# A four-layer GNN on one core: the gathered rows of the edge layer go to SBUF by ScalarE, and DMA transfers get 128 or 120 lanes

## The chip, the cores and the metric

The kernel runs on one core of one Trainium2 chip. The metric is the device time of one execution in microseconds; lower is better. The time before is the median of three runs.

## The reference

A graph has 3125 nodes with 96 features and 53125 edges, sorted by destination, self loops included. Four networks follow each other, each behind a layer norm with ReLU and with a residual: three GCN layers, a message layer with an MLP on every edge, graph attention, and SAGE.

```
h = jnp.maximum(_layernorm(x, axis=-1), 0.0)
x = x + _L0_gnn_ref(h, edge_index, ...)      # 3 GCN layers: segment_sum(norm * (h @ W.T)[row], col)
h = jnp.maximum(_layernorm(x, axis=-1), 0.0)
x = x + _L1_gnn_ref(h, edge_index, edge_attr, ...)
...
def _L1_gnn_ref(x, edge_index, edge_attr, ...):
    node_feat = _mlp(x, W_node, ...)             # relu(x @ W + b), then a batch norm
    edge_feat = _mlp(edge_attr, W_edge, ...)
    row, col = (edge_index[0], edge_index[1])
    message = jnp.concatenate([x[row], x[col], edge_feat], axis=1)
    message = _mlp(message, W_msg, ...)
    agg = jax.ops.segment_sum(message, col, num_segments=node_feat.shape[0])
    return agg + node_feat
```

The edge layer is this message layer: for each edge the source node's part `x[row] @ W` (called P, `src_part` in DRAM), the destination node's part (Q, `dst_part`), and four edge attributes, then ReLU, sums for the batch norm over all edges, and a sum per destination node.

## The kernel before

**Layout.** Nodes lie on P = 125 lanes in B = 25 blocks. The edges are cut into 125 runs of T = 425, one per lane. The other networks multiply with a dense matrix of edge counts, 3125 by 3125, which lies in SBUF as `counts_T` and is made at the start in 157 windows (NWIN) by one-hot matmuls (L1269) of hots that VectorE writes (L669, L670). For each node block ScalarE also counts, over the runs, how many edges lie below it (`count_row`, L1613, a "run row"); GpSimd gathers for that from `dst_runs` (L509). Each third window has one such row, 50 in all. Six of the 25 blocks' counts (the lent counts, CT_dram) go to DRAM while SBUF is needed for other things, and come back later.

**Edge attributes' sums.** Between the matmuls of the GCN layers TensorE works through 26 groups of edge attributes (L1310), which SP loads (L384) as TensorE gets through them, between stores of lent counts and of zeros (L397, to `dst_part_at_first_edge`).

**The edge layer's loop.** 85 chunks of G = 5 edges per lane (`edge_step`, `traffic` and their fellows, by a loop over pairs of four chunks in hardware registers). Each engine has its own instruction stream and waits on semaphores. For chunk i:

- GpSimd gathers source parts by indirect DMA (L548), one DMA for each of the chunk's edges per lane: five for the first five chunks (BY_PE = 5), four after, where the fifth edge's row (index G-1) is made by TensorE.
- TensorE adds into PSUM (`psR`) the products of the destination's first edge and of ScalarE's features (L1450), and in the place G-1 also the gathered row, by a matmul with the identity of `by_pe` (L1454). It makes the attributes' products of chunk i+1 (L1441), and then a share of the gather: in a group of four chunks, `gather_share` goes over 25 node blocks in shares of 7, 6, 6 and 6; each block has two matmuls (L1477, L1478) of P's halves by a one-hot matrix of 500 source indices. Last come the batch norm's sums over chunk i-1 (`add_squares`, L1469).
- VectorE writes the hots (L942), each for one node block, for the share of the next chunk. After them it copies row G-1 from PSUM to Z (L979, which counts up `last_rows`), waits for the gathered rows, adds `psR` to the other four (L981), does five scan steps of two instructions (L952, L966) that carry the destination's part and the running sum along the lane, and adds (L990, which counts up `z_ready`).
- ScalarE copies features (L1698); in a group's last chunk it copies the 500 gathered rows from PSUM, scaled, to `by_pe` (L1709; it waits for the group's last gather matmul); then it does ReLU (L1711, waits for z_ready) and squares (L1714).
- SP loads `edge_attr` (L418) and the destination's rows (Dr, L428), stores running sums (SO to S_dram, L433) and loads source indices (`src_32`, L437).

Behind the loop SP brings back the node part (NF), whose batch norm VectorE does (L863), and GpSimd gathers the running sums at each node's last edge (L559).

In `edge_step` of VectorE before:

```
                else:
                    dve.tensor_copy(z[:, G - 1, :], psR[c % 2][:, G - 1, :]).then_inc(last_rows, 1)
                    dve.wait_ge(rows_here[slot], gathers_upto(it, c))
                    dve.tensor_tensor(z[:, 0:G - 1, :], psR[c % 2][:, 0:G - 1, :], z[:, 0:G - 1, :], ALU.add).then_inc(src_in, 1)
                    dve.wait_ge(last_rows, i - (BY_PE - 1))
```

Of the kernel before, what the change touches and what calls it, by code (L numbers as in the profile page):

```python
# [23 lines left out]
P = 125  # L24
B = N // P
# [38 lines left out]
BY_DVE = 3  # L64


def build_program(nc, x, dst_tiles, src_tiles, dst_lanes, dst_runs, src_runs, src_last_steps, edge_attr_T, weights_T,
# [3 lines left out]
    with ctx:  # L71
# [41 lines left out]
        ROWS = sb("node_row_params", [P, 4, D], fp32)  # L113
# [10 lines left out]
        zeros = sb("zeros", [P, ZW], fp32)  # L124
# [45 lines left out]
        SO, Dr = (take(P, 2 * G * D).rearrange("p (s k c) -> p s k c", s=2, k=G) for _ in range(2))  # L170
# [21 lines left out]
        NF = CT_words[:, NWORDS - B * D:].rearrange("p (b c) -> p b c", c=D)  # L192
        by_pe = take(D, 500)
        src_32 = take(P, 500).bitcast(i32)
# [163 lines left out]
        def _(sp):  # L358
# [11 lines left out]
            sp.dma_start(X[:, :, :], x.rearrange("(b p) c -> p b c", p=P)).then_inc(ld_x, 16)  # L370
            for k, row in enumerate((11, 12, 13, 4)):
                sp.dma_start(ROWS[:, k, :], bias_rows[row:row + 1, :].to_broadcast([P, D])).then_inc(ld_p, 16)
# [7 lines left out]
            for i, (e0, tiles, n) in enumerate(STAT_GROUPS):  # L380
# [4 lines left out]
                if i in LENT_AT:  # L385
                    if i == 1:
                        sp.wait_ge(ct_done, 1)
                    for b in LENT_AT[i]:
                        sp.dma_start(CT_dram[:, b, :], CT_lent[:, b, :]).then_inc(ct_stored, 16)
                if i == 3:  # L390
                    sp.wait_ge(hT_psum, NG)
                    sp.dma_start(X[:, :, :], x.rearrange("(b p) c -> p b c", p=P)).then_inc(ld_x, 16)
# [12 lines left out]
            for k in range(4):  # L405
                sp.dma_start(ROWS[:, k, :], bias_rows[14 + k:15 + k, :].to_broadcast([P, D])).then_inc(ld_p, 16)
            sp.dma_start(dst_sb, dst_runs).then_inc(ld_dst, 16)
            sp.wait_ge(pq_ready, 1)
            sp.dma_start(Q_dram.rearrange("(b p) c -> p b c", p=P), H).then_inc(q_stored, 16)
            sp.wait_ge(pq_ready, 2)  # L410
            sp.dma_start(P_dram.rearrange("(b p) c -> p b c", p=P), Y).then_inc(p_stored, 16)
            sp.wait_ge(ea_ones, 1)
            sp.dma_start(src_idx, src_runs).then_inc(ld_idx, 16)
# [6 lines left out]
            def load_dst(it, c):  # L420
# [7 lines left out]
                sp.dma_start(Dr[:, slot, :, :], F_runs[:, bass.ds(i * G, G), :]).then_inc(ld_d[slot], 16)  # L428

            def store(it, c):  # L430
                i = it * 4 + c
                sp.wait_ge(s_step, i * G + G)
                sp.dma_start(S_runs[:, bass.ds(i * G, G), :], SO[:, c % 2, :, :]).then_inc(st_s[c % 2], 16)  # L433

            def load_src(g):
                reach(sp, src_read, g)
                sp.dma_start(src_32, src_last_steps[:, bass.ds(g * (4 * P) + BY_PE * P, 4 * P)].to_broadcast([P, 4 * P])).then_inc(src_loaded, 16)  # L437
# [16 lines left out]
            sp.dma_start(NF_dram.rearrange("(b p) c -> p b c", p=P), NF).then_inc(nf_stored, 16)  # L454
            load_dst(0, 0)
            sp.wait_ge(nf_stored, 16)
# [7 lines left out]
            sp.dma_start(NF, NF_dram.rearrange("(b p) c -> p b c", p=P)).then_inc(nf_back, 16)  # L464
            sp.wait_ge(node_part_done, 1)
            for b in range(2):
                sp.dma_start(CT_lent[:, b, :], CT_dram[:, b, :]).then_inc(ct_back, 16)

            sp.wait_ge(layer_done, 2)
            for k, row in enumerate((18, 19, 20, 9)):  # L470
                sp.dma_start(ROWS[:, k, :], bias_rows[row:row + 1, :].to_broadcast([P, D])).then_inc(ld_p, 16)
# [1352 lines left out]
```

## Time and profile before

| | before |
|---|---|
| runs | 1718.58, 1722.52, 1726.98 us; median 1722.52 |
| profiled execution | 1727.18 us |
| span of its trace | 1725.3 us |
| instructions | 24977 |
| mean granted TensorE clock | 0.870 |
| TensorE (PE) busy | 1351.9 us (78%) |
| VectorE (DVE) busy | 1259.4 us (73%) |
| ScalarE (ACT) busy | 760.4 us (44%) |
| GpSimd (POOL) busy | 825.8 us (48%) |

The span is the time between the first and the last instruction of the profiled execution. Busy times are shares of it over stages that differ much: about 40 to 240 us make the counts, 250 to 520 us are the GCN layers, 715 to 1225 us the edge layer's loop, and attention and SAGE follow. Where one engine's busy share is high, that tells who may pace a stage; who does is told by the waits.

How to read rows: in the stretches, a row has the window in us, its length, then for each engine busy time and count of instructions (PE, PEld for weight loads, DVE, ACT, POOL), the granted TensorE clock (1.00 is 2.4 GHz, 0.50 is 1.2 GHz), the DMA share (how much of the core's 16 DMA engines is busy) and GB/s. In the page's groups a row has line, engine and operation, out<-in, count, then busy time and mean ns, then the idle time ahead and what ended most of it. In the waits a row has who waited for whom, us in total, times, and the longest. In the rows in order of time: start, duration, engine, line, operation, out<-in with shapes, how many were joined, and in brackets the idle time ahead and what ended it. SPq is SP's own queue.

### The profile page before, as it was taken

How to read it: one execution, taken by the hardware profiler on the slowest of the kernel's cores; microseconds unless marked ns; L12 is line 12 of the kernel's file. 1: busy time of each engine (PE TensorE's matmuls, PEld its weight loads, DVE VectorE, ACT ScalarE, POOL GpSimd, SP SyncE). 2: the span in 40 equal slices, each digit the busy share in tenths (PEclk: the TensorE clock that was granted, in tenths of full speed). 3: DMA queues.
4: the chain of work that ended last, by engine and by line, in shares of the span. 5: the costliest groups of instructions: out<-in, count | busy, mean ns of one | idle time of the engine just before them, and what ended most of it. 6: DMA issues, size and time to landing. Idle time of an engine off the chain costs nothing.

```text
span 1725.3 us, 24977 instructions
## 1 busy us (share of the span) xinstructions
PE 1351.9 (78%) x6709; PEld 842.9 (49%) x6709; DVE 1259.4 (73%) x3812; ACT 760.4 (44%) x1398; POOL 825.8 (48%) x658
## 2 busy tenths in 40 slices
PE   5556666788999965899999999999622578788593
PEld 4233333444555555567767676677422322222352
DVE  8799999513232162689998998998578999996635
ACT  0588888443444420233333333333101679888110
POOL 2532322000000038888888888888552478888001
PEclk9798889898999975899999999999556589899797
DMA  2111111233322114344444444444311000000001
GB/s 51 35 46 45 46 46 36 85 112 115 102 96 82 43 39 112 96 123 117 118 122 119 118 119 122 120 119 122 90 55 76 0 1 1 1 0 1 3 1 28
DMA packets 103788, 119.06 MB, mean 69 GB/s; under 512 B 54124, under 2 KB 95909, under 8 KB 103710
## 3 DMA queue, kind: packets, MB, share of 16 engines
q1 hardware_dynamic: 70366, 87.98, 16.2%
q0 software_dynamic: 33344, 30.15, 8.0%
q8 instruction: 36, 0.59, 0.1%
q14 instruction: 42, 0.34, 0.1%
HBM read 66.11 MB, written 51.49 MB: 68 GB/s over the span
## 4 chain that ended last, share of the span: by engine, by line
DVE 38%; PE 21%; DMA 15%; issue 10%; POOL 9%; ACT 4%; SPq 2%; DVEq 1%; ACTq 0%; POOLq 0%
PE PS L1321 10%; POOL arena L548 8%; DMA arena<-src_part,counts_T 7%; DVE arena L670 7%; DVE arena L669 6%; DVE PS L1104 4%; DMA running_sums<-arena 3%; DVE arena L1125 3%; DVE arena L966 3%; PE PS L1359 2%; DMA dst_part_at_first_edge<-zeros 2%; ACT arena L1741 2%; DVE arena L952 2%; DVE arena L942 1%; POOL dst_part_at_first_edge L531 1%
## 5 line engine op out<-in xcount | busy, mean ns | idle before, releaser
L548 POOL DMA_INDIRECT arena<-src_part,counts_T x345 | 437.6, 1268 | 105.2 <-issue 77.2
L1269 PE MATMUL PS<-arena 125*125 125x500 f16 x588 | 167.9, 446 | 98.9 <-DVE arena L670 75.6
L577 POOL TENSOR_TENSOR arena<-arena 125x500 f32<-125x500 f32 (+1 forms) x175 | 196.5, 1153 | 91.3 <-ACT arena L1741 90.4
L1321 PE MATMUL PS<-counts_T,arena 125*96 125x500 f16 (+1 forms) x1050 | 218.7, 365 | 6.7 <-DVE arena L774 6.7
L1548 PE MATMUL PS<-arena 125*97 125x500 f32 (+1 forms) x350 | 179.1, 617 | 41.3 <-DVE arena L1125 35.3
L670 DVE TENSOR_SCALAR arena<-arena 125x500 f16<-125x500 int16 x588 | 206.1, 351 | 0.0
L1269 PEld LDWEIGHTS PS<-arena 125*125 125x125 bf16 x588 | 93.2, 161 | 173.6 <-issue 148.4
L1321 PEld LDWEIGHTS PS<-counts_T,arena 125*96 125x96 f16 x1050 | 120.7, 127 | 108.6 <-issue 37.8
L1711 ACT ACTIVATE arena<-arena 125x480 f32<-125x480 f32 x85 | 51.4, 605 | 270.1 <-DVE arena L990 270.0
L509 POOL DMA_INDIRECT arena<-dst_runs,row_of x50 | 88.0, 1760 | 170.3 <-ACT arena L1613 159.2
L1477 PE MATMUL PS<-arena,counts_T 125*96 125x500 f16 x380 | 151.5, 399 | 19.2 <-DVE arena L942 19.2
L669 DVE TENSOR_SCALAR arena<-arena 125x125 bf16<-125x125 int16 x588 | 156.8, 267 | 10.4 <-PE PS L1269 10.2
L806 DVE TENSOR_TENSOR arena<-PS,arena 125x384 f32<-125x384 f32 (+1 forms) x21 | 10.8, 515 | 206.4 <-PE PS L1332 206.4
L523 POOL TENSOR_TENSOR arena<-X,lnm 125x480 f32<-125x480 f32 x5 | 4.9, 989 | 306.5 <-DVE lnm L840 306.5
L1478 PE MATMUL PS<-arena,counts_T 125*96 125x500 f16 x380 | 147.7, 389 | 0.0
L952 DVE SCALAR_TENSOR_TENSOR arena<-arena 125x96 f32<-125x96 f32 x424 | 134.6, 318 | 1.5 <-DMA arena<-dst_part_at_first_edge 1.2
L966 DVE SCALAR_TENSOR_TENSOR arena<-arena 125x96 f32<-125x96 f32 x424 | 133.8, 316 | 0.8 <-ACT arena L1711 0.7
L1450 PEld LDWEIGHTS PS<-W,counts_T 96*125 96x125 f32 x850 | 111.3, 197 | 39.4 <-issue 35.6
L1548 PEld LDWEIGHTS PS<-arena 125*97 125x97 f32 x350 | 52.6, 186 | 154.5 <-DVE arena L1125 136.3
L942 DVE TENSOR_SCALAR arena<-counts_T,node_id 125x500 f16<-125x500 int16 x380 | 123.7, 390 | 2.4
L1741 ACT ACTIVATE arena<-arena 125x500 f32<-125x500 f32 (+1 forms) x175 | 115.9, 663 | 14.8 <-PE PS L1548 14.6
L1125 DVE SCALAR_TENSOR_TENSOR arena<-PS,counts_T 125x500 f32<-125x500 f32 (+1 forms) x175 | 108.2, 622 | 18.7 <-ACT PS L1749 18.2
(343 smaller groups left out, 2597.5 us busy)
## 6 DMA issues: line engine op xcount, KB each, us to landing
dst_part_at_first_edge<-zeros SPq DMA_DIRECT2D x120, 166.0 KB
arena<-dst_part_at_first_edge SPq DMA_DIRECT2D x85, 234.4 KB
running_sums<-arena SPq DMA_DIRECT2D x85, 234.4 KB
arena<-src_part,counts_T POOLq DMA_INDIRECT x345, 4.5
counts_T<-src_last_steps SPq DMA_DIRECT2D x21, 244.1 KB
lent_counts<-counts_T SPq DMA_DIRECT2D x6, 762.9 KB
counts_T<-lent_counts SPq DMA_DIRECT2D x6, 762.9 KB
X<-x SPq DMA_DIRECT2D x2, 1171.9 KB
```

Of the source, the lines that this page charges most:

```text
L548: pool.indirect_dma_start(out=Z[:, slot, k, :], out_offset=None, in_=P_dram, in_offset=bass.IndirectOffsetOnAxis(ap=src_idx[:, i * G + k:i ...
L577: pool.tensor_tensor(v, v, dst_rows[:, k % 2, 0, 0:nn], ALU.add).then_inc(att_added, 1)
L669: dve.tensor_scalar(onehotL[:, r, :], iota_w[:, 0:P], keyL[:, s:s + 1], None, ALU.is_equal)
L670: dve.tensor_scalar(onehotR[r], iota_w[:, :], keyR[:, s:s + 1], None, ALU.is_equal).then_inc(onehots, 1)
L952: dve.scalar_tensor_tensor(QB[:, slot, k, :], prev, same[:, bass.ds(i * G + k, 1)], Dr[:, slot, k, :], ALU.mult, ALU.add).then_inc(q_step, 1)
L966: dve.scalar_tensor_tensor(SO[:, slot, k, :], prev, same[:, bass.ds(i * G + k, 1)], y, ALU.mult, ALU.add).then_inc(s_step, 1)
L1125: dve.scalar_tensor_tensor(att[:, j % SLOTS, 0:nn], EXPS[j % ESLOTS][:, 0:nn], WEIGHT_BOUND, CT[:, i, n0:n0 + nn], ALU.min, ALU.mult).then ...
L1269: pe.matmul(PS[0:P, bass.ds(regs[j], B * W)], onehotL[:, hot(s), :], onehotR[hot(s)], start=False, stop=True, skip_group_check=True).then_ ...
L1321: last = pe.matmul(PS[0:D, 512 * (k % 2):512 * (k % 2) + nn], SPL[:, s, b, :] if isinstance(b, int) else SPL[:, s, bass.ds(b, 1), :].rearr ...
L1477: pe.matmul(gathered, PH[:, 0, b, :], src_hot[hot_slot(q, b)], start=b == 0, stop=False)
L1548: pe.matmul(PSO[k % 2][:, 0:nn], HS[:, i, :], att[:, j % SLOTS, 0:nn], start=i == 0, stop=i == B - 1).then_inc(att_psum, 1)
L1741: act.activation(att[:, j % SLOTS, 0:nn], dst_rows[:, k % 2, 1, 0:nn], ACT.Abs, bias=a_src_abs[:, i:i + 1]).then_inc(abs_done, 1)
```

## The change

Three parts. First, ScalarE copies row G-1 of each chunk with a gathered row from PSUM to Z, and VectorE's copy goes; the wait for `last_rows` moves ahead of VectorE's add. Second, transfers of 125 lanes become transfers of 128 lanes where both sides can be padded (the zeros, Dr, the stored sums, the source indices, the row parameters), and elsewhere two transfers, of lanes 0 to 119 and of lanes 120 to 124 (x, P, Q, the node part, lent counts, run tables, the output); the counts of the semaphores double there. VectorE clears lanes 96 to 127 of the sums' tile once, and waits for the last stored sums ahead of the node part's batch norm. Third, ScalarE's run rows begin at window 14 in place of window 2, and from window 137 on stand in two windows of three; the square root for x stands in window 97 in place of 87.

```diff
+LANES = (slice(0, 120), slice(120, 125))
+FULL = 128
+ROWS_FROM, ROWS_DENSE = 14, 137
...
-        F_dram = nc.dram_tensor("dst_part_at_first_edge", [E, D], fp32).ap()
-        S_dram = nc.dram_tensor("running_sums", [E, D], fp32).ap()
+        F_dram = nc.dram_tensor("dst_part_at_first_edge", [FULL * T, D], fp32).ap()
+        S_dram = nc.dram_tensor("running_sums", [FULL * T, D], fp32).ap()
...
                     for b in LENT_AT[i]:
-                        sp.dma_start(CT_dram[:, b, :], CT_lent[:, b, :]).then_inc(ct_stored, 16)
+                        for lanes in LANES:
+                            sp.dma_start(CT_dram[lanes, b, :], CT_lent[lanes, b, :]).then_inc(ct_stored, 16)
...
-                        sp.dma_start(F_dram.rearrange("(p j) c -> p (j c)", p=P)[:, w0:w0 + ZW], zeros[:, :]).then_inc(d_zero[t], 16)
+                        sp.dma_start(F_dram.rearrange("(p j) c -> p (j c)", p=FULL)[:, w0:w0 + ZW], zeros[:, :]).then_inc(d_zero[t], 16)
...
-                sp.dma_start(Dr[:, slot, :, :], F_runs[:, bass.ds(i * G, G), :]).then_inc(ld_d[slot], 16)
+                sp.dma_start(Dr_all[:, slot, :, :], F_runs[:, bass.ds(i * G, G), :]).then_inc(ld_d[slot], 16)
...
-                sp.dma_start(S_runs[:, bass.ds(i * G, G), :], SO[:, c % 2, :, :]).then_inc(st_s[c % 2], 16)
+                sp.dma_start(S_runs[:, bass.ds(i * G, G), :], SO_all[:, c % 2, :, :]).then_inc(st_s[c % 2], 16)
...
-            sp.dma_start(NF, NF_dram.rearrange("(b p) c -> p b c", p=P)).then_inc(nf_back, 16)
+            for lanes in LANES:
+                sp.dma_start(NF[lanes], NF_dram.rearrange("(b p) c -> p b c", p=P)[lanes]).then_inc(nf_back, 16)
...
-                sp.dma_start(out.rearrange("(b p) c -> p b c", p=P)[:, G * g:G * g + G, :], X[:, G * g:G * g + G, :]
-                             ).then_inc(stored, 16)
-            sp.wait_ge(stored, 16 * NG)
+                for lanes in LANES:
+                    sp.dma_start(out.rearrange("(b p) c -> p b c", p=P)[lanes, G * g:G * g + G, :], X[lanes, G * g:G * g + G, :]
+                                 ).then_inc(stored, 16)
+            sp.wait_ge(stored, 32 * NG)
...
+            link(dve.memset(SO_all[96:FULL], 0.0))
...
-                    dve.tensor_copy(z[:, G - 1, :], psR[c % 2][:, G - 1, :]).then_inc(last_rows, 1)
                     dve.wait_ge(rows_here[slot], gathers_upto(it, c))
+                    dve.wait_ge(last_rows, i - (BY_PE - 1))
                     dve.tensor_tensor(z[:, 0:G - 1, :], psR[c % 2][:, 0:G - 1, :], z[:, 0:G - 1, :], ALU.add).then_inc(src_in, 1)
-                    dve.wait_ge(last_rows, i - (BY_PE - 1))
...
+            dve.wait_ge(st_s[0], 16 * (NCH // 2 + 1))
...
-                if w % 3 == 2 and w // 3 < 2 * B:
-                    count_row(w // 3)
-                elif w < 3 * B:
+                if n_rows < 2 * B and w >= ROWS_FROM and (w % 3 == 2 or w >= ROWS_DENSE and w % 3 == 0):
+                    count_row(n_rows)
+                    n_rows += 1
+                elif w < 3 * B and w % 3 < 2:
...
                     act.activation(by_pe, gathered, ACT.Copy, scale=p_scales[0:D, 1:2]).then_inc(by_pe_ready, 1)
+                if not isinstance(i, int) or i >= BY_PE:
+                    act.wait_ge(rpart_psum, i + 1)
+                    act.wait_ge(s_step, (i - 3) * G)
+                    act.activation(Z[:, c % 4, G - 1, :], psR[c % 2][:, G - 1, :], ACT.Copy).then_inc(last_rows, 1)
                 act.wait_ge(z_ready, i + 1)
```

**The order on ScalarE.** The rows are a chunk with the group's last share, in the loop's body. Before, the scaled copy of the gathered rows is followed by the ReLU (waits z_ready) and the squares:

```order
L1698 ACTIVATE counts_T<-PS 96x625 [waits rpart_psum,pre_psum]
L1707 ISA
L1709 ACTIVATE counts_T<-PS,p_scales 96x500 [waits rpart_psum,src_hots_used]
L1711 ACTIVATE arena<-arena 125x480 [waits z_ready]
L1714 ACTIVATE arena<-arena 125x480 [waits sq_summed,y_done]
```

Now the copy of row G-1 (125x96, L1736) stands between the scaled copy and the ReLU:

```order
L1721 ACTIVATE counts_T<-PS 96x625 [waits rpart_psum,pre_psum]
L1730 ISA
L1732 ACTIVATE counts_T<-PS,p_scales 96x500 [waits rpart_psum,src_hots_used]
L1735 REGISTER_ALU [waits rpart_psum]
L1736 ACTIVATE arena<-PS 125x96 [waits s_step]
L1738 ACTIVATE arena<-arena 125x480 [waits z_ready]
L1741 ACTIVATE arena<-arena 125x480 [waits sq_summed,y_done]
```

In a chunk without the last share, L1732 is absent and L1736 follows the features (L1721).

**The order on VectorE.** The rows are the same chunk, from the last add of the chunk ahead (L990) to the first scan step's wait. Before, the copy L979 stands between the six hots and the add L981, and `last_rows` is waited for behind the add:

```order
L990 TENSOR_TENSOR arena<-arena 125x480 [waits src_in,q_step]
L296 REGISTER_ALU
L942 TENSOR_SCALAR arena<-counts_T,node_id 125x500 [waits src_hots_used]
L942 TENSOR_SCALAR arena<-counts_T,node_id 125x500 x2
L942 TENSOR_SCALAR counts_T<-counts_T,node_id 125x500 x3
L974 REGISTER_ALU
L979 COPY arena<-PS 125x96 [waits rpart_psum]
L980 ISA
L981 TENSOR_TENSOR arena<-PS,arena 125x384 [waits rows_here0]
L983 ISA [waits last_rows]
L951 REGISTER_ALU [waits ld_d0]
```

Now the copy is gone and the add L1001 waits for both:

```order
L1009 TENSOR_TENSOR arena<-arena 125x480 [waits src_in,q_step]
L303 REGISTER_ALU
L962 TENSOR_SCALAR arena<-counts_T,node_id 125x500 [waits src_hots_used]
L962 TENSOR_SCALAR arena<-counts_T,node_id 125x500 x2
L962 TENSOR_SCALAR counts_T<-counts_T,node_id 125x500 x3
L994 REGISTER_ALU
L999 ISA [waits rpart_psum]
L1001 TENSOR_TENSOR arena<-PS,arena 125x384 [waits last_rows,rows_here0]
L1002 ISA
L971 REGISTER_ALU [waits ld_d0]
```

TensorE's order is the same as before, and GpSimd's too, but for the larger DRAM tiles and the doubled semaphore counts.

## Rows read from the trace of the kernel before

**Rows 1.** Stretches: weight loads, feature stretch, edge loop.

```profile
4.00:8.00 4.00, 0.00 (x0) 0.00 (x0) 3.62 (x9) 0.00 (x0) 2.25 (x8) 1.00 0.50 122
435.00:510.00 75.00, 75.00 (x412) 41.73 (x412) 15.18 (x26) 38.52 (x42) 0.00 (x0) 1.00 0.32 104
715.00:1225.00 510.00, 497.61 (x2874) 355.72 (x2874) 450.80 (x1557) 164.44 (x262) 405.57 (x321) 0.96 0.44 118
```

**Rows 2.** The page's group of gathers, and waits from 720 to 1225 us.

```profile
L548 POOL DMA_INDIRECT arena<-src_part,counts_T x345 | 437.6, 1268 | 105.2 <-issue 77.2
...
DVE arena L981 <- DMA arena<-src_part,counts_T: 51.6, 49, 2.4
...
PE PS L1477 <- DVE arena L942: 6.0, 9, 1.3
```

**Rows 3.** VectorE in order of time, one chunk with the last share.

```profile
820.25 0.25 DVE L979 COPY arena<-PS 125x96 f32<-125x96 f32 x1
822.10 0.56 DVE L981 TENSOR_TENSOR arena<-PS,arena 125x384 f32<-125x384 f32 x1 [1.59 <-DMA arena<-src_part,counts_T]
...
826.03 2.10 DVE L942 TENSOR_SCALAR arena<-counts_T,node_id 125x500 f16<-125x500 int16 x7
```

**Rows 4.** ScalarE in order of time: a small copy, and three scaled copies.

```profile
602.51 0.27 ACT L1607 ACTIVATE arena<-PS 96x125 f32<-96x125 f32 x1 [3.07 <-PE PS L1321]
...
774.29 0.67 ACT L1709 ACTIVATE counts_T<-PS,p_scales 96x500 f32<-96x500 f32 x1 [1.98 <-PE PS L1478]
...
823.09 0.67 ACT L1709 ACTIVATE counts_T<-PS,p_scales 96x500 f32<-96x500 f32 x1 [1.98 <-PE PS L1478]
...
1198.52 0.67 ACT L1709 ACTIVATE counts_T<-PS,p_scales 96x500 f32<-96x500 f32 x1 [1.98 <-PE PS L1478]
```

**Rows 5.** TensorE in order of time, around the shares of one group.

```profile
798.49 0.97 PE L1469 MATMUL PS<-arena,ones 125*125 125x480 f32 x2
...
822.89 0.97 PE L1469 MATMUL PS<-arena,ones 125*125 125x480 f32 x2
...
826.44 0.41 PE L1477 MATMUL PS<-arena,counts_T 125*96 125x500 f16 x1
...
829.43 0.97 PE L1469 MATMUL PS<-arena,ones 125*125 125x480 f32 x2
```

**Rows 6.** TensorE in order of time behind a wait, and that stretch's clock.

```profile
751.43 0.52 PE L1477 MATMUL PS<-arena,counts_T 125*96 125x500 f16 x1 [1.28 <-DVE arena L942]
...
756.11 0.97 PE L1469 MATMUL PS<-arena,ones 125*125 125x480 f32 x2
...
753.00:755.00 2.00, 2.00 (x6) 1.01 (x5) 2.00 (x9) 0.00 (x0) 1.69 (x2) 0.50 0.48 113
```

**Rows 7.** ScalarE's first run row, and a wait of 38 to 90 us.

```profile
62.10 0.65 ACT L1613 ACTIVATE arena<-arena 125x425 int32<-125x425 int32 x1 [15.60 <-DMA arena<-dst_runs,row_of]
...
DVE arena L669 <- PE PS L1269: 9.9, 3, 7.5
```

**Rows 8.** TensorE in order of time, GCN layers 0 and 1.

```profile
323.76 6.25 PE L1321 MATMUL PS<-counts_T,arena 125*96 125x500 f16 x18 [2.13 <-DVE arena L774]
...
377.81 2.00 PE L1310 MATMUL PS<-arena,eW 5*96 5x500 f32 x8 [5.25 <-DMA arena<-edge_attr_T]
...
422.50 0.46 PE L1332 MATMUL PS<-weights,arena 96*125 96x96 f32 x2 [0.36 <-ACT arena L1607]
...
428.09 6.96 PE L1321 MATMUL PS<-counts_T,arena 125*96 125x500 f16 x18 [2.37 <-DVE arena L774]
...
513.25 0.46 PE L1332 MATMUL PS<-weights,arena 96*125 96x96 f32 x2 [0.36 <-ACT arena L1607]
```

**Rows 9.** Behind the loop: VectorE, GpSimd, and SP's wait at the end.

```profile
1248.90 4.16 DVE L863 TENSOR_REDUCE bn_rows<-counts_T 125x96 f32<-125x2400 f32 x1 [5.63 <-DMA counts_T<-node_part]
...
1233.33 1.30 POOL L559 DMA_INDIRECT arena<-running_sums,row_of  x1 [4.34 <-DMA running_sums<-arena]
...
SPq L71 <- DMA out<-X: 5.5, 1, 5.5
```

More of the change, by code:

```diff
@@ L123, in build_program @@
         ecols = sb("ecols", [D, 6], fp32)
-        zeros = sb("zeros", [P, ZW], fp32)
+        zeros = sb("zeros", [FULL, ZW], fp32)
         esum = sb("esum", [D, 2, len(STAT_GROUPS)], fp32)
@@ L169, in build_program @@
         squares = take(P, G * P)
-        SO, Dr = (take(P, 2 * G * D).rearrange("p (s k c) -> p s k c", s=2, k=G) for _ in range(2))
+        SO_all, Dr_all = (take(FULL, 2 * G * D).rearrange("p (s k c) -> p s k c", s=2, k=G) for _ in range(2))
+        SO, Dr = SO_all[0:P], Dr_all[0:P]
         same = take(P, T)
@@ L191, in build_program @@
         src_idx = take(P, T).bitcast(i32)
-        NF = CT_words[:, NWORDS - B * D:].rearrange("p (b c) -> p b c", c=D)
+        NF = CT_words[0:P, NWORDS - B * D:].rearrange("p (b c) -> p b c", c=D)
         by_pe = take(D, 500)
-        src_32 = take(P, 500).bitcast(i32)
+        src_32_all = take(FULL, 500).bitcast(i32)
+        src_32 = src_32_all[0:P, :]
         src_16 = take(P, 250).bitcast(i16)
@@ L369, in _ @@
             sp.wait_ge(runs_below_sum, 1)
-            sp.dma_start(X[:, :, :], x.rearrange("(b p) c -> p b c", p=P)).then_inc(ld_x, 16)
+            for lanes in LANES:
+                sp.dma_start(X[lanes, :, :], x.rearrange("(b p) c -> p b c", p=P)[lanes]).then_inc(ld_x, 16)
             for k, row in enumerate((11, 12, 13, 4)):
-                sp.dma_start(ROWS[:, k, :], bias_rows[row:row + 1, :].to_broadcast([P, D])).then_inc(ld_p, 16)
+                sp.dma_start(ROWS_all[:, k, :], bias_rows[row:row + 1, :].to_broadcast([FULL, D])).then_inc(ld_p, 16)
             for t in range(4):
@@ L405, in _ @@
             for k in range(4):
[L406 to L407 removed]
+                sp.dma_start(ROWS_all[:, k, :], bias_rows[14 + k:15 + k, :].to_broadcast([FULL, D])).then_inc(ld_p, 16)
+            for lanes in LANES:
+                sp.dma_start(dst_sb[lanes], dst_runs[lanes]).then_inc(ld_dst, 16)
             sp.wait_ge(pq_ready, 1)
[L409 removed]
+            for lanes in LANES:
+                sp.dma_start(Q_dram.rearrange("(b p) c -> p b c", p=P)[lanes], H[lanes]).then_inc(q_stored, 16)
             sp.wait_ge(pq_ready, 2)
[L411 removed]
+            for lanes in LANES:
+                sp.dma_start(P_dram.rearrange("(b p) c -> p b c", p=P)[lanes], Y[lanes]).then_inc(p_stored, 16)
             sp.wait_ge(ea_ones, 1)
[L413 removed]
+            for lanes in LANES:
+                sp.dma_start(src_idx[lanes], src_runs[lanes]).then_inc(ld_idx, 16)
             def load_attr(it, c):
@@ L453, in _ @@
             sp.wait_ge(prod_used, EDGE_PRODUCTS + 3 * NG + 1)
-            sp.dma_start(NF_dram.rearrange("(b p) c -> p b c", p=P), NF).then_inc(nf_stored, 16)
+            for lanes in LANES:
+                sp.dma_start(NF_dram.rearrange("(b p) c -> p b c", p=P)[lanes], NF[lanes]).then_inc(nf_stored, 16)
             load_dst(0, 0)
-            sp.wait_ge(nf_stored, 16)
+            sp.wait_ge(nf_stored, 32)
             load_src(0)
@@ L1639, in _ @@
             steps = act.alloc_register("steps_upto")
+            n_rows = 0
             for w in range(NWIN):
```

53 lines of the change are left out of this document (30 added, 23 removed).

## The prediction

> **What bounds the kernel now.** I read three views in this order. First the stretches [rows 1]: the edge layer's loop (715 to 1225 us) is the largest part and no engine dominates it: TensorE is busy 498 of its 510 us, VectorE 451, GpSimd 406. Second, who waits for whom there [rows 2]. GpSimd's gathers last 1.268 us and each has 0.305 us of idle ahead of it (105.2 us over 345), nearly all of it put down to issue: GpSimd is never held up, and 16 gathers (four chunks) cost it 25.2 us. VectorE waits 49 times, 51.6 us in all, for gathered rows. TensorE waits for VectorE only nine times, 6.0 us. So GpSimd and TensorE pace the loop together and VectorE has the slack. Third, one group of four chunks in order of time. From one scaled copy of the gathered rows (L1709) to the next is the length of a group: (1198.52 - 774.29) / 17 = 24.95 us [rows 4]. The undisturbed group from 798.49 to 822.89 takes 24.40 [rows 5], in which TensorE shows no wait of its own.
>
> Elsewhere wide transfers are the slow thing. The feature stretch moves 104 GB/s at a DMA share of 0.32, which is 5 of 16 engines, while the weight loads at the start, 96 lanes each, reach 0.50 [rows 1]: lane counts differ in how many engines they use.
>
> **The rows by ScalarE.** VectorE loses an 0.25 us copy per chunk [rows 3], 80 times, some 20 us; it has slack at that place (the copy is followed by the wait for the gather), so this gives nothing to the loop. ScalarE gains an activation of 125x96 from PSUM, priced by a similar one at 0.27 us [rows 4]. What matters is where it stands. ScalarE works in order, and VectorE's add (L981 before) now also waits for last_rows, so everything ahead of the copy on ScalarE is ahead of the add, and behind the add wait VectorE's ten scan steps, z_ready, and the next hots, for which TensorE waits.
>
> In the chunk with the last share the copy stands behind the scaled copy, which waits for TensorE's last gather matmul of the group. Now the add starts at 822.10 [rows 3], before those matmuls end, and the scaled copy starts at 823.09 after 1.98 us of idle [rows 4]. After the change: 823.09, plus 0.58 until the next activation can start (0.67 less the overlap of neighbours), plus 0.27, plus 0.04 for the semaphore: the add starts at 823.98, 1.9 us later. From the add to the next group's first hot is 826.03 - 822.10 = 3.93 [rows 3], and TensorE's first gather matmul follows 0.41 later [rows 3, 5]. So TensorE starts at 828.3 where it started at 826.44 with next to no idle. It has nothing else to do there: its next work is that share. Idle per group 2.0 us (an estimate; 2.4 where the first hot takes longer). In the other three chunks the copy stands only behind ScalarE's features, TensorE has a chunk of work queued, and I count nothing.
>
> The loop then is a closed ring: last gather matmul, scaled copy, copy, add, scan, first hot, and TensorE's 24.4 us of work. Period 24.4 + 2.0 = 26.4 against 24.95. GpSimd's 25.2 fits inside. Nineteen such chunks give 18 periods: +26 us. Ahead of them (chunks 0 to 7) and in the last four chunks, which have no hots, I count nothing.
>
> **The clock.** TensorE's clock can fall behind such an idle. At 751.43 it had idled 1.28 us, and the share with seven hots then lasted to 756.11, 4.68 us, in place of the 3.0 that separate 826.44 and 829.43; the granted clock was 0.50, which is 1.2 GHz in place of 2.4 [rows 5, 6]. Price 1.6 us. Of the nine short idles [rows 2] not all can have had this at a mean clock of 0.96 [rows 1]; the new one is longer than each of them and comes in every group. I take two of three groups: 12 x 1.6 = +19. Bounds: 0 and +29.
>
> **Run rows later.** ScalarE stands at its first run row for 15.60 us until 62.10, and VectorE's hots then wait 9.9 us in three waits for TensorE [rows 7]. This stretch belongs to VectorE, so the 9.9 is on the path. With the first row at window 14 ScalarE has twelve more windows of its other work before it needs the landing, which covers most or all of the 15.6. At the end rows come in two of three windows, and each needs its gather two rows earlier: perhaps 1 us late. Sum -9, bounds 0 and -9.9. The same rows end at the same window (149) as before.
>
> **Wide transfers.** Layer 0 of the first network runs from 323.76 to 422.50 and layer 1 from 428.09 to 513.25: 98.7 against 85.2, with the same matmuls. The difference is waits for edge attributes (5.25 at 377.81 and smaller ones) and slower matmuls behind them [rows 8]; the attribute loads stand on SP behind the zeros and the stored counts. If the wide ones take 15 or 16 engines this goes: -13. Bounds 0 and -13.6. Behind the loop VectorE waits 5.63 for the node part, GpSimd 4.34 for the last stored sums, and the two chains meet at the block sums: -5. At the end SP waits for the last output; three times the engines save about half: -2.5. Bounds for both together 0 and -11 [rows 9]. In the loop stores and loads leave the engines sooner, but gathers issue at GpSimd's pace, and after the change the ring above waits for no DMA: nothing.
>
> The Trainium skill, DMA: Bandwidth & Descriptors, section on why a DMA increments its semaphore by 16, says that a direct copy uses the largest number of engines up to 16 that divides its outer dimension: 5 for 125 lanes, 15 for 120, 16 for 128. The trace's 0.32 agrees for 125; no row shows 120 or 128. Its rules for kernel authors also advise against splitting one transfer over disjoint partitions, since both halves share engines; by that alone the split transfers would gain nothing and the time would be some 7 us longer than my sum.
>
> The 32 lanes of SO cleared by VectorE are 960 elements each; the add's 0.56 us for 384 [rows 3] makes that 1.4 us at most. It stands ahead of the loop, where VectorE goes on to wait for the first gathered rows and GpSimd's scatters run on untouched: nothing. If that cover were gone it would cost 1.4 us. The extra issues on SP lie beside its long waits.
>
> **Sum**, against the profiled execution's 1727.2 us: -9 - 13 - 5 - 2.5 + 26 + 19 = +15.5, so 1742.7. That execution is 4.7 above the median of the timed runs, so on their scale 1738.
>
> **Rivals.** (B) The ring holds but the clock does not fall: +26 - 29.5 = -3.5, 1719. For it: nine idles of 6.0 us in all left the loop's mean clock at 0.96 [rows 1, 2], so not each of them cost much; against it: the one of 1.28 did [rows 6].
> (C) Faster. The ring never closes because the loop can hide the later add: TensorE's idle before the seven hots stays under 0.55 us (24.95 - 24.40), the point from which the loop grows. Then only the gains count: 1722.5 - 29.5 = 1693, and if quicker landings also bring every group to 24.40, 1683. For it: VectorE waits for DMA at this very add now, and it lacks four copies; against it: the scaled copy starts later than the add in nearly all groups, and in-order ScalarE can't go round it.
> (D) The transfers don't speed up: the five-lane rests go to the same five engines, or memory is the limit. Only -9 is left: 1722.5 - 9 + 45 = 1758. Against it: the 0.50 of the weight loads.
>
> **Chances.** My forecast (A, ring and clock) 0.47, B 0.17, C 0.24, D 0.12. A's own range is 1726 to 1758 (clock from few groups to all, idle 2.0 to 2.4). The range that holds 8 in 10 must reach into C and to D: 1694 to 1758. A measurement here can tell about 0.5%, 8.6 us: slower is A and D, 0.59; same is B, 0.17; faster is C, 0.24.
>
> **What would show each step.** Ring: VectorE's add waits for ScalarE about 1 to 3 us once per four chunks, TensorE waits for the hots 18 times about 2 us, scaled copies 26.4 us apart or more, and GpSimd begins to wait for the scan. Clock: granted clock under 0.96 over the loop. Run rows: no 15.6 us wait of ScalarE, no 7.5 us wait of VectorE. Transfers: DMA share above 0.32 in the feature stretch, layer 0 as long as layer 1, no wait for the node part. I am wrong if the scaled copies stay 25 us apart, or if the loop's gathers stay the pace.

## The result: slower by 2.8%, and the profile after

The changed kernel takes 1772.75 us (median of 4 runs, 1772.2 to 1775.17) against 1723.86 us of the kernel before: the ratio is 1.028 with an interval of 1.0256 to 1.0306. The forecast was 1738 us in a range of 1694 to 1758. The direction was right, the size was a third of the true one, and the time lies 15 us outside the range.

The page of the kernel after: the span, two engines' busy times, and the groups of the gathers, of the first of the two gather matmuls, and of VectorE's add. GpSimd's gathers answer to the first of [rows 2]: their idle grew from 105.2 to 175.7 us, and what ends the largest part of it (86.6 us) is no longer their own issue but VectorE's scan. The last line shows the new wait: VectorE stands 143 us ahead of its add, 141 of them for ScalarE's copy.

```profile
span 1770.6 us, 25127 instructions
...
PE 1378.6 (78%) x6709; PEld 852.3 (48%) x6709; DVE 1246.0 (70%) x3733; ACT 772.7 (44%) x1478; POOL 840.1 (47%) x658
...
L567 POOL DMA_INDIRECT arena<-src_part,counts_T x345 | 435.0, 1261 | 175.7 <-DVE arena L986 86.6
...
L1497 PE MATMUL PS<-arena,counts_T 125*96 125x500 f16 x380 | 174.2, 459 | 55.7 <-DVE arena L962 55.7
...
L1001 DVE TENSOR_TENSOR arena<-PS,arena 125x384 f32<-125x384 f32 x80 | 44.4, 555 | 143.1 <-ACT arena L1736 141.4
```

Where the 45.3 us between the two spans went, from the same instructions in both traces:

| stretch | before | after | difference |
|---|---|---|---|
| start to the last matmul of the counts | 304.9 | 306.2 | +1.3 |
| to the last feature matmul of GCN layer 2 | 298.1 | 282.1 | -16.0 |
| to the first scaled copy of the loop | 118.5 | 115.1 | -3.4 |
| first to last scaled copy, 19 groups | 477.0 | 551.0 | +74.0 |
| to the node part's first reduction | 50.4 | 46.9 | -3.5 |
| to the end | 476.4 | 469.3 | -7.1 |

So the loop lost 74 us and everything else gained 29. A group of four chunks takes 29.0 us on the mean (551.0 / 19) against 25.1 before. The trace in order of time, one group of the kernel after. First ScalarE:

```profile
1050.78 0.67 ACT L1732 ACTIVATE counts_T<-PS,p_scales 96x500 f32<-96x500 f32 x1 [1.98 <-PE PS L1498]
1051.35 0.24 ACT L1736 ACTIVATE arena<-PS 125x96 f32<-125x96 f32 x1
1055.16 0.60 ACT L1738 ACTIVATE arena<-arena 125x480 f32<-125x480 f32 x1 [3.57 <-DVE arena L1009]
```

Then VectorE, which stands 3.47 us ahead of the add and then writes the seven hots:

```profile
1051.69 0.56 DVE L1001 TENSOR_TENSOR arena<-PS,arena 125x384 f32<-125x384 f32 x1 [3.47 <-ACT arena L1736]
1054.48 0.65 DVE L1009 TENSOR_TENSOR arena<-arena 125x480 f32<-125x480 f32 x1
...
1055.58 2.48 DVE L962 TENSOR_SCALAR arena<-counts_T,node_id 125x500 f16<-125x500 int16 x7
```

And TensorE, which has done its attribute matmuls (L1461), idles 2.29 us for the first hot and then takes 5.83 us for the share of seven, where [rows 5] had 2.99. The hots come in time (all seven take 2.48 us); it is the granted clock that is at 0.50 in the share (second fence, columns as in [rows 1]):

```profile
1052.76 1.31 PE L1461 MATMUL PS<-counts_T,eW 5*96 5x125 f32 x10
1056.35 0.65 PE L1497 MATMUL PS<-arena,counts_T 125*96 125x500 f16 x1 [2.29 <-DVE arena L962]
...
1062.18 0.97 PE L1489 MATMUL PS<-arena,ones 125*125 125x480 f32 x2
```

```profile
1057.00:1059.00 2.00, 2.00 (x7) 0.93 (x6) 2.00 (x8) 0.20 (x2) 1.70 (x2) 0.50 0.70 231
...
715.00:1225.00 510.00, 471.69 (x2593) 327.31 (x2592) 385.37 (x1308) 155.40 (x301) 358.62 (x289) 0.92 0.39 107
```

The second of these rows is the stretch of the loop in [rows 1]: its mean clock is 0.92, where it was 0.96.

This is the ring of the prediction, link by link: scaled copy, copy, add, scan, hot, TensorE. It holds in all 19 groups: the idle ahead of the first hot is 2.33 us on the mean (1.92 to 3.57) against 0.27 before. The share of seven then takes 4.7 and 5.8 us in turn, 5.21 on the mean against 3.34. All of TensorE's waits for hots, not the first hot's alone, were 0.32 us a group before. So (2.33 - 0.32) of idle and (5.21 - 3.34) of slow shares make 3.88 us a group, times 19 is 73.7 of the 74.0.

### The profile page after: what moved, and what is told of

It reads as the page before. It is cut to its first block, busy times and chain, and to the rows that moved or that the text cites. A ratio compares the mean times of both kernels' runs of the same rounds, so it can differ in the third digit from the quotient of the medians.

```text
span 1770.6 us, 25127 instructions
## 1 busy us (share of the span) xinstructions
PE 1378.6 (78%) x6709; PEld 852.3 (48%) x6709; DVE 1246.0 (70%) x3733; ACT 772.7 (44%) x1478; POOL 840.1 (47%) x658
## 4 chain that ended last, share of the span: by engine, by line
PE 50%; DVE 35%; issue 6%; ACT 3%; DMA 3%; POOL 2%; DVEq 0%; ACTq 0%; SPq 0%
PE PS L1341 12%; PE PS L1497 8%; PE PS L1498 7%; DVE arena L689 7%; DVE PS L1124 5%; DVE arena L688 5%; PE PS L1461 4%; DVE arena L1145 4%; PE PS L1470 4%; PE PS L1489 3%; DMA arena<-dst_runs,row_of 2%; PE PS L1379 2%; POOL arena L567 2%; PE PS L1319 2%; PE PS L1330 2%
## 5 line engine op out<-in xcount | busy, mean ns | idle before, releaser
L567 POOL DMA_INDIRECT arena<-src_part,counts_T x345 | 435.0, 1261 | 175.7 <-DVE arena L986 86.6
L1289 PE MATMUL PS<-arena 125*125 125x500 f16 x588 | 168.8, 449 | 99.4 <-DVE arena L689 68.0
L1341 PE MATMUL PS<-counts_T,arena 125*96 125x500 f16 (+1 forms) x1050 | 213.7, 360 | 6.7 <-DVE arena L793 6.7
L1497 PE MATMUL PS<-arena,counts_T 125*96 125x500 f16 x380 | 174.2, 459 | 55.7 <-DVE arena L962 55.7
L528 POOL DMA_INDIRECT arena<-dst_runs,row_of x50 | 106.5, 2131 | 160.7 <-ACT arena L1633 149.3
L1289 PEld LDWEIGHTS PS<-arena 125*125 125x125 bf16 x588 | 94.0, 162 | 174.0 <-issue 149.3
L1498 PE MATMUL PS<-arena,counts_T 125*96 125x500 f16 x380 | 169.3, 446 | 0.0
L1001 DVE TENSOR_TENSOR arena<-PS,arena 125x384 f32<-125x384 f32 x80 | 44.4, 555 | 143.1 <-ACT arena L1736 141.4
```

The costliest lines, as they stand in the source:

```text
L567: pool.indirect_dma_start(out=Z[:, slot, k, :], out_offset=None, in_=P_dram, in_offset=bass.IndirectOffsetOnAxis(ap=src_idx[:, i * G + k:i ...
L1289: pe.matmul(PS[0:P, bass.ds(regs[j], B * W)], onehotL[:, hot(s), :], onehotR[hot(s)], start=False, stop=True, skip_group_check=True).then_ ...
L1341: last = pe.matmul(PS[0:D, 512 * (k % 2):512 * (k % 2) + nn], SPL[:, s, b, :] if isinstance(b, int) else SPL[:, s, bass.ds(b, 1), :].rearr ...
L1497: pe.matmul(gathered, PH[:, 0, b, :], src_hot[hot_slot(q, b)], start=b == 0, stop=False)
L1498: pe.matmul(gathered, PH[:, 1, b, :], src_hot[hot_slot(q, b)], start=False, stop=b == B - 1).then_inc(src_hots_used, 1)
```

## The experiments

Each ran beside the kernel before on the same chip.

### Which part costs, and which wait

**The copy alone.** The kernel before with the first part of the change and nothing else:

```diff
-                    dve.tensor_copy(z[:, G - 1, :], psR[c % 2][:, G - 1, :]).then_inc(last_rows, 1)
                     dve.wait_ge(rows_here[slot], gathers_upto(it, c))
+                    dve.wait_ge(last_rows, i - (BY_PE - 1))
                     dve.tensor_tensor(z[:, 0:G - 1, :], psR[c % 2][:, 0:G - 1, :], z[:, 0:G - 1, :], ALU.add).then_inc(src_in, 1)
-                    dve.wait_ge(last_rows, i - (BY_PE - 1))
...
+                if not isinstance(i, int) or i >= BY_PE:
+                    act.wait_ge(rpart_psum, i + 1)
+                    act.wait_ge(s_step, (i - 3) * G)
+                    act.activation(Z[:, c % 4, G - 1, :], psR[c % 2][:, G - 1, :], ACT.Copy).then_inc(last_rows, 1)
                 act.wait_ge(z_ready, i + 1)
```

> The kernel before with the first part alone: ScalarE copies row G-1 behind the scaled copy, VectorE's add waits for it; transfers and run rows as before. Theory 1 (the late copy alone costs the loop its 74 us: 29.0 in place of 25.1 us a group, 2.3 of idle before the seven hots and 1.9 of clock): 1798 us, ratio 1.043, groups 29.0 us apart. Theory 2 (the wide transfers share in it, because the padded loads and stores of the loop collide with the gathers): groups under 28 us, ratio under 1.035.

Measured: 1798.44 us, ratio 1.0432 (1.0389 to 1.0475). Groups take 28.8 us on the mean, in turn 28.4 and 29.6 as in the changed kernel. The first part makes the loop's loss by itself; theory 2 falls.

**The rest alone.** The changed kernel with VectorE's copy and its order of waits put back (the same lines the other way round).

> The changed kernel with VectorE's copy put back: wide transfers and later run rows alone. Theory 1: groups 25.1 us as before, and what the other stages gained stays (1.3 lost in the counts, 16 gained in the GCN layers, about 4 ahead of and 3.5 behind the loop, 7 in attention and at the end): 1696 us, ratio 0.984. Theory 2 (wide transfers slow the loop): groups above 26 us, 1713 us or more.

Measured: 1701.26 us, ratio 0.9874 (0.9841 to 0.9908). Groups are 25.25 us, where they were 25.11. The time is 5 us above the expected 1696, where from was not looked into; the two parts add up to the change: 1.0432 and 0.9874 multiply to 1.030.

**The wait behind the scan.** The changed kernel, with one wait moved. The first add reads and writes the rows 0 to G-2 alone; row G-1 is first read by the chunk's last add.

```diff
-                    dve.wait_ge(last_rows, i - (BY_PE - 1))
                     dve.tensor_tensor(z[:, 0:G - 1, :], psR[c % 2][:, 0:G - 1, :], z[:, 0:G - 1, :], ALU.add).then_inc(src_in, 1)
...
                 dve.wait_ge(src_in, i + 1)
+                if not isinstance(i, int) or i >= BY_PE:
+                    dve.wait_ge(last_rows, i - (BY_PE - 1))
                 dve.tensor_tensor(z, z, QB[:, c % 2, :, :], ALU.add).then_inc(z_ready, 1)
```

> The changed kernel, but VectorE waits for last_rows ahead of its last add of the chunk, behind the scan, and no longer ahead of the first add, which does not touch row G-1. Theory 1 (only the add's wait closes the ring): the copy ends at the latest 1.9 us behind the add's old start and the scan lasts 2.3, so nothing waits: groups 24.4 to 25.1 us, 1682 to 1696 us, ratio 0.976 to 0.984, no idle of TensorE above 1.3 us, no share of seven hots above 4.7. Theory 3 (ScalarE as a whole has become too full or too late for its order, whichever instruction waits): groups stay above 27 us.

Measured: 1696.99 us, ratio 0.9853 (0.9819 to 0.9887). 16 of 19 groups take exactly 24.40 us and the mean is 24.85, within the forecast; the time is 1 us above its upper end. Waits of this kernel from 720 to 1225 us (who waited for whom, total, times, longest): TensorE waits twice for hots, 2.0 us in all, where [rows 2] had 6.0, and the last add waits eight times for the copy, 5.1 us.

```profile
DVE arena L1000 <- DMA arena<-src_part,counts_T: 51.7, 53, 4.2
...
DVE arena L1010 <- ACT arena L1737: 5.1, 8, 1.2
...
PE PS L1498 <- DVE arena L962: 2.0, 2, 1.4
```

**The copy first.** The changed kernel with ScalarE's copy and its two waits ahead of the scaled copy, the add's wait left as it was.

> The changed kernel, but ScalarE's copy of row G-1 stands ahead of the scaled copy in the chunk with the last share (still behind the next chunk's features); the add waits for it as in the change. Theory 1 (it is the scaled copy ahead of it that costs): the add of the last share's chunk starts when the gather has landed, groups 24.4 to 25.2, about 1690 us, ratio 0.981. Theory 4 (the copy's place behind the next chunk's features costs too, since these wait for TensorE's attribute matmuls in every chunk, up to 1.9 us): the last share's chunk is mended but the other three still hold VectorE 1 to 3 us each, groups 26 or more, 1712 us or more.

Measured: 1699.03 us, ratio 0.9868 (0.9832 to 0.9904), groups 25.05 us. The groups are as expected, the time is 9 us above the expected 1690. In its waits of the same stretch VectorE still waits 39 times for the copy, which still stands behind the next chunk's features. That is 33.4 us, and it costs the loop nothing that can be told (25.05 us a group against 24.85 with the wait moved):

```profile
DVE arena L1001 <- ACT arena L1730: 33.4, 39, 2.1
...
DVE arena L1001 <- DMA arena<-src_part,counts_T: 29.1, 28, 4.6
```

So of the waits that the change adds, only the one in the one chunk of four counts, where the copy stands behind the scaled copy. Theory 3 falls with the run before this one, theory 4 with this one.

### What the clock reacts to

I took the clock's fall for a price of the idle. TensorE's idle ahead of the first hot can be filled without moving the hot: in each group's first chunk, before the attribute matmuls are counted as done. The first group of the 19 lies ahead of the hardware loop and has no fill.

**Fill with the attribute matmuls.** Eight of them (5 rows, f32) a second time.

```diff
-                for k in range(G):
+                for k in [n % G for n in range(13 if share_at(it, c - 1) is not None and share_at(it, c - 1)[1] == 0 and not isinstance(it, int) else G)]:
                     last = pe.matmul(psE[:, k, :], eW[0:DE + 1, :], ea[:, slot, k * P:(k + 1) * P], start=True, stop=True)
```

> The changed kernel, but in each group's first chunk TensorE does 8 of the next chunk's attribute matmuls a second time (same operands, same place in PSUM), some 2.1 us of work where it now idles 2.3 us ahead of the seven hots. Nothing else moves, and the first hot comes no earlier. Theory 1 (the price of the idle is doubled by the clock): idle 0.2 to 0.4, the share of seven hots back at 3.0 us in place of 4.7 and 5.8, groups 26.7 to 27.1 in place of 29.0, 1729 to 1737 us, ratio 1.003 to 1.008. Theory 5 (the share is slow because VectorE delivers the hots slowly, or the clock falls for another reason than the idle): the share stays near 5 us, groups 29, 1773 us.

Measured: 1775.08 us, ratio 1.0295 (1.0257 to 1.0332). The idle went down to 0.25 and 0.57 us, and nothing else changed: the shares are 5.84 and 4.67 us as in the changed kernel, mean group 29.03. Theory 1, that the length of the idle makes the clock fall, fell with it; that the rest of it is enough is left, and the runs with twelve decide on that.

**Fill with full-row matmuls.** Ten of the gather's own kind in their place:

```diff
+                if not isinstance(it, int) and c - 1 == BY_PE:
+                    for n in range(10):
+                        pe.matmul(PS[0:D, 0:G * D], PH[:, 0, n, :], PH[:, 1, 0:G, :].rearrange("p b c -> p (b c)"), start=True, stop=True)
                 for k in range(G):
```

> The changed kernel with ten extra matmuls of the gather's own kind (125 rows, 96 columns of weights, 480 wide, f16) into a place of PSUM that the attribute matmuls then overwrite, in each group's first chunk, in place of the eight repeated attribute matmuls of the run before: again some 2.1 us of work, idle 0.25 to 0.57 left. Theory 9 (an idle engine and one busy with five-row matmuls are alike for the clock; full-row matmuls hold it): share of seven hots 3.0 us, groups 26.7 to 27.1, 1729 to 1737 us, ratio 1.003 to 1.008. Theory 10 (the idle of 0.25 to 0.57 that is left is enough, or the clock falls at this place for another reason): shares stay 4.7 and 5.8, 1773 us.

Measured: 1734.47 us, ratio 1.0066 (1.0047 to 1.0085). The share is 2.99 us and the group 26.75, but for the first; theory 9 holds.

**Twelve of either kind**, so that no idle is left.

> The same with twelve such matmuls, 2.6 us of work, so that the first hot is there before TensorE asks for it and no idle is left. Theory 9: like the run with ten, 1730 to 1740 us, share 3.0. Theory 10, first form (any idle there is enough): share 3.0 here and not in the run with ten. Theory 10, second form (another reason): shares stay 4.7 and 5.8, 1773 us or more.

> The changed kernel with twelve repeated attribute matmuls (five rows), 3.1 us of work, so that no idle is left, to set beside the run with twelve full-row ones. Theory 9: the clock falls nevertheless, shares stay at 4.5 us or more, 1770 to 1785 us. Theory 10, first form: share 3.0, 1735 us.

Measured: 1734.79 us, ratio 1.0073 (1.0048 to 1.0098), with full rows, and 1791.15 us, ratio 1.039 (1.0363 to 1.0418), with five rows. The latter is 6 us above the expected range, in the direction of theory 9; theory 10 falls in both forms. The four beside the changed kernel (group: mean of 19, so the unfilled first one, 29.9 us, is in it):

| fill | idle left | share of seven | group | time |
|---|---|---|---|---|
| none | 2.29 | 4.7 and 5.8 | 29.0 | 1772.75 |
| 8 of five rows | 0.25 and 0.57 | 4.7 and 5.8 | 29.0 | 1775.08 |
| 10 of 125 rows | 0.26 | 3.0 | 26.9 | 1734.47 |
| 12 of five rows | 0 | 4.4 to 5.8 | 29.9 | 1791.15 |
| 12 of 125 rows | 0 | 3.0 | 27.0 | 1734.79 |

Rows in order of time of the run with twelve five-row ones, which had no wait, and the stretch inside it (columns as in [rows 1]): TensorE is busy all the time, the 17 attribute matmuls (34 passes, two for each) take 4.85 us, and the granted clock is 0.54 and then 0.50, which is 1.2 GHz.

```profile
1125.35 4.85 PE L1461 MATMUL PS<-counts_T,eW 5*96 5x125 f32 x34
1130.13 0.65 PE L1497 MATMUL PS<-arena,counts_T 125*96 125x500 f16 x1
...
1135.46 0.97 PE L1489 MATMUL PS<-arena,ones 125*125 125x480 f32 x2
```

```profile
1128.00:1129.00 1.00, 1.00 (x8) 1.00 (x7) 0.87 (x3) 0.95 (x2) 0.80 (x1) 0.54 0.23 15
1129.00:1130.00 1.00, 1.00 (x6) 0.85 (x5) 1.00 (x5) 0.00 (x0) 0.90 (x1) 0.50 0.76 224
```

And of the run with ten full-row ones, the same place, with the clock at 1.00 in the share:

```profile
1082.57 2.19 PE L1462 MATMUL PS<-counts_T 125*96 125x480 f16 x10
1084.69 1.31 PE L1464 MATMUL PS<-counts_T,eW 5*96 5x125 f32 x10
1086.26 0.41 PE L1500 MATMUL PS<-arena,counts_T 125*96 125x500 f16 x1 [0.26 <-DVE arena L962]
...
1089.26 0.97 PE L1492 MATMUL PS<-arena,ones 125*125 125x480 f32 x2
```

```profile
1087.00:1088.00 1.00, 1.00 (x7) 0.56 (x6) 1.00 (x5) 0.10 (x1) 0.69 (x2) 1.00 1.00 353
```

The fill also prices the two halves of the loss: without the fall a group would take 26.8 us, so of the 3.9 us a group lost, 1.7 are the later hot and 2.2 the clock. Rows, data type and width (five rows, f32, 125; 125 rows, f16, 480) changed together between the two kinds of fill; which of them decides was not tried, nor why shares of 4.7 and 5.8 us alternate. The Trainium skill, TensorE: Matmul & The Clock Gate, part on the clock gate, says that the hardware sets the gate by how busy the array has been. The run with twelve five-row matmuls bears that out only if busy is not read as "a matmul is running": the engine was busy 1.00 of the time and its clock fell.

### The first gather of the counts

**Later run rows alone**, on the kernel before.

> The kernel before with the later run rows alone. Theory 6 (the first gather's issue on GpSimd cannot end while VectorE writes hots without a break: it lasted 19.1 us before and 37.7 after, and in both ended 1.3 us after VectorE had come to a stop; ScalarE's wait for it merely moved from 62 to 81 us): no gain in the counts, VectorE still stands 7.5 us once, and the denser rows at the end cost 1 to 2: 1727 us, ratio 1.001 (0.999 to 1.003), first gather 37 us or more. Theory 7 (my forecast: the landing has a fixed time and twelve windows more cover it): 1717 us, ratio 0.995, ScalarE's wait of 12 to 16 us gone.

Measured over 12 runs: 1722.38 us, ratio 0.9986 (0.9969 to 1.0003): no gain that can be told, and theory 7's 0.995 is outside. Theory 6's 1.001 lies just above the interval, its range (0.999 to 1.003) overlaps it. GpSimd in order of time in that run: the first gather lasts 37.69 us, as in the changed kernel, and 19.08 in the kernel before.

```profile
39.38 37.69 POOL L510 DMA_INDIRECT arena<-dst_runs,row_of  x1 [10.88 <-DVE arena L662]
77.38 1.21 POOL L510 DMA_INDIRECT arena<-dst_runs,row_of  x1 [0.31 <-issue]
```

**A pause.** The kernel before, where VectorE waits once, ahead of its first hot, until GpSimd is through with its first gather:

```diff
+                    if n == 0:
+                        pool.engine_nop().then_inc(first_issued, 1)
...
             dve.wait_ge(slot_free, BANKS)
+            dve.wait_ge(first_issued, 1)
             for s in range(S):
```

> The kernel before, but VectorE waits ahead of its first hot until GpSimd has issued its first gather of run rows. Theory 6: the issue lasts 1.2 to 2 us in place of 19.1, VectorE begins its hots about 2 us later, the rows land at 46 us, ScalarE's 15.6 and VectorE's 7.5 us waits go: 6 to 8 us gained, 1718 us, ratio 0.996. Theory 8 (the first gather is slow by itself, from its code or descriptors, whatever VectorE does): VectorE stands 19 us at 39 us, and the time is 10 us or more longer: 1735 us.

Measured over 12 runs: 1715.39 us, ratio 0.9958 (0.9939 to 0.9976). GpSimd in that run:

```profile
39.38 1.43 POOL L510 DMA_INDIRECT arena<-dst_runs,row_of  x1 [10.87 <-DVE arena L664]
41.12 1.21 POOL L510 DMA_INDIRECT arena<-dst_runs,row_of  x1 [0.31 <-issue]
```

The same instruction takes 1.43 us in place of 19.08 for a wait of 1.9 us on VectorE. ScalarE's wait for the first row, 15.60 us in [rows 7], is gone. Theory 8 falls.

### The best version

**Wait behind the scan, pause, and run rows from window 2.** Wide transfers stay.

> The best of the parts: the changed kernel with VectorE's wait for last_rows ahead of the chunk's last add, the pause ahead of the first hot, and run rows from window 2 as before. Wide transfers stay. Theory 6: the 1.3 us of the later rows and the 6 to 8 us of the first gather are gained against the 1697 us of the version with the wait moved: 1689 us, ratio 0.979 to the kernel before. Theory 8: 1707 us or more.

Measured: 1689.36 us, ratio 0.9796 (0.9768 to 0.9824): 2.0% faster than before and 4.7% faster than the changed kernel.

**The same with ScalarE's copy ahead of the features too.**

> The best version so far (wait behind the scan, pause ahead of the first hot, run rows from window 2) with ScalarE's copy ahead of the next chunk's features too. Theory 1: nothing on TensorE's path waits for this copy any more, so its place is worth little: groups stay at 24.4 with a few longer ones, 1685 to 1690 us, ratio 0.978 to 0.980. Theory 4 (the place behind the features costs): 1680 us or less.

Measured: 1694.75 us, ratio 0.9829 (0.9806 to 0.9852). The time is 5 us above the expected range. No gain; the two intervals overlap, and theory 4 (1680 or less) falls here too.

## Why the prediction was right in direction and wrong in size

**The ring: right in place, a little small.** Each named link shows in the rows. In the terms of the sum it cost 1.7 us x 19 = 32, where I had 26. In the changed kernel the copy takes 0.24 us (0.27 forecast), starts 0.57 behind the scaled copy (0.58), and the add to the first hot is 3.89 us (3.93). The idle is 2.29 where I had 2.0, and there are 19 periods, not 18. GpSimd does begin to wait for the scan. The three other chunks, which I had counted at nothing, do wait, but cost nothing that can be told, as the run with the copy first shows. "GpSimd is never held up" was read too strongly: issue ended 77.2 of the 105.2 us of its idle [rows 2], not nearly all; the sum does not rest on it.

**The clock: the step that failed.** "I take two of three groups: 12 x 1.6 = +19" was wrong twice. The clock falls in every group, and every second time it costs 2.84 us, not 1.6 (nor the 1.68 that 4.68 - 3.0 is); 2.2 us a group on the mean, 42 us over the loop, where the sum had 19 and its bounds ended at 29. Some 7 us of such falls were in the kernel before already. The base of the estimate was a single row behind an idle of 1.28 us [rows 6], and I tied the price to idle time. The trace of before speaks against that: behind an idle of 1.04 us the share of seven lasts 3.00 us, behind one of 0.34 us it lasts 4.67.

```profile
1077.63 0.41 PE L1477 MATMUL PS<-arena,counts_T 125*96 125x500 f16 x1 [1.04 <-DVE arena L942]
...
1080.63 0.97 PE L1469 MATMUL PS<-arena,ones 125*125 125x480 f32 x2
...
1102.45 0.41 PE L1477 MATMUL PS<-arena,counts_T 125*96 125x500 f16 x1 [0.34 <-DVE arena L942]
...
1107.12 0.97 PE L1469 MATMUL PS<-arena,ones 125*125 125x480 f32 x2
```

The fill shows that idle is not needed: five-row matmuls that kept TensorE busy let the clock fall as well, and full-row ones in the same place held it. Why the fall comes in each group of the changed kernel, where the one before had it in four of 19, stays open. That the later hot lengthens the stretch of sums, attribute matmuls and waiting between two shares is my reading of it; no run varies that stretch alone. "Two of three" had nothing behind it.

**Run rows: wrong by 10 us.** I took the landing as of fixed length and the later start as twelve windows of cover. The changed kernel shows the wait of 15.60 us [rows 7] again, as 12.30, at 80.72 us:

```profile
80.72 0.65 ACT L1633 ACTIVATE arena<-arena 125x425 int32<-125x425 int32 x1 [12.30 <-DMA arena<-dst_runs,row_of]
...
83.26 0.26 DVE L688 TENSOR_SCALAR arena<-arena 125x125 bf16<-125x125 int16 x1 [7.54 <-PE PS L1289]
...
39.33 37.69 POOL L528 DMA_INDIRECT arena<-dst_runs,row_of  x1 [10.82 <-DVE arena L680]
```

The same place in the kernel before:

```profile
39.32 19.08 POOL L509 DMA_INDIRECT arena<-dst_runs,row_of  x1 [10.81 <-DVE arena L661]
...
64.63 0.26 DVE L669 TENSOR_SCALAR arena<-arena 125x125 bf16<-125x125 int16 x1 [7.54 <-PE PS L1269]
```

What was late was not the transfer but its issue on GpSimd, and that lasted until VectorE stopped: 83.26 less 7.54 is 75.72, and the issue ends at 77.02, 1.3 us behind. In the kernel before, VectorE stood still from 57.09 (64.63 less 7.54) and the issue ended at 58.40, again 1.3 behind. ScalarE's wait for the row was what made VectorE stop (by way of TensorE's matmuls, L1269 and L1289 in the brackets), so covering the wait only moved it. The run with the pause shows the other end: with VectorE held back the issue is short. The Trainium skill, SBUF - State Buffer, section on SBUF's two separate sides, says that a DMA issued from GpSimd can be starved of its descriptors while VectorE runs an instruction in a two-port mode, which locks the port pair that the two share. The first gather is such a case in its look (37.69 against 1.43 us), but no run shows in which mode the hots ran. The second gather of the run with the pause does not agree: it took 1.21 us while VectorE wrote hots without a break. What sets the first apart stays open.

**Wide transfers: right, and somewhat better.** Layer 0 runs from 324.04 to 408.31 us, 84.3 against 98.7, layer 1 in 83.6 against 85.2 [rows 8]. That is -16.0 with layer 2 where I had -13, and no wait for edge attributes is left. The DMA share of layer 0 rose from 0.33 to 0.48 (first row of the second fence). In layer 1, where I had named a share above 0.32 as the sign, it is 0.30 (second row): that sign did not show, and the gain there is 1.6 us.

```profile
324.04 6.07 PE L1341 MATMUL PS<-counts_T,arena 125*96 125x500 f16 x18 [2.13 <-DVE arena L793]
...
408.31 0.46 PE L1352 MATMUL PS<-weights,arena 96*125 96x96 f32 x2 [0.36 <-ACT arena L1627]
```

```profile
323.00:408.00 85.00, 83.91 (x470) 47.42 (x470) 21.46 (x43) 38.73 (x44) 0.00 (x0) 0.97 0.48 138
423.00:500.00 77.00, 74.77 (x435) 43.00 (x433) 17.52 (x35) 36.47 (x41) 0.00 (x0) 1.00 0.30 105
```

Behind the loop the node part no longer waits for its transfer [rows 9] and the gathers of sums wait 1.51 in place of 4.34; -3.5 where I had -5, as the chunks behind the last scaled copy took 1.6 us longer (27.8 against 26.2 us to VectorE's last add of the loop). From VectorE's last write of X to the span's end it takes 4.5 us in place of 9.9, -5.4 where I had -2.5. The split transfers are among these (the node part, the output), for which the rule that the prediction cites against splitting gave no gain; the measurement decides against that rule for 125 lanes. I had not counted 3.4 us gained between the GCN layers and the loop.

```profile
1288.05 1.21 POOL L578 DMA_INDIRECT arena<-running_sums,row_of  x1 [1.51 <-DMA running_sums<-arena]
...
1301.26 4.16 DVE L882 TENSOR_REDUCE bn_rows<-counts_T 125x96 f32<-125x2400 f32 x1
...
1764.87 1.22 DVE L1240 SCALAR_TENSOR_TENSOR X<-arena,X 125x480 f32<-125x480 f32 x2
```

**The sum.** Of the 30 us between forecast (+15.5 on the profiled execution) and trace (+45.3), the loop makes 29 (74 against 45) and the run rows 10; the transfers give 9.5 back.

## What to carry to other kernels

Moving a small copy to an idle engine moves it behind everything that stands ahead of it there; look for the one chunk in which something late stands ahead, and put the wait for it at the first instruction that reads the copied data, not at the first of the step. Do not price what a TensorE stall does to the clock by its idle time alone: in this loop small matmuls in place of the idle gave nothing back, full-row ones did. When a first transfer is late, look whether its issue or its landing is: covering a late issue with more work of the engine that holds it up only moves it.

## What the runs showed of the hardware that I had not expected

- TensorE's granted clock fell to 0.50 in the middle of matmuls without a wait: 34 passes of five rows took 4.85 us. Ten matmuls of 125 rows in the same place kept it at 1.00. In the kernel before it fell behind an idle of 0.34 us and not behind one of 1.04.
- One indirect DMA's issue on GpSimd lasted 19.08, 37.69 or 1.43 us, by what VectorE did meanwhile.
- With 120 + 5 lanes in place of 125, the kernel ends 4.5 us behind the output's last write in place of 9.9, with twice as many stores.
